# An LSTM, graph and attention kernel on one core: each engine gets its own written order of work for the whole run, and the eight banks of PSUM become one pool

## What was changed

The sorted list of pieces, the loop over passes and the fixed roles of the banks are gone. `ORDER` holds a literal list for PE, ACT, DVE, POOL and SP, each covering the whole run from first to last instruction. A word names group, kind and place: `3cA2/7` is group 3, gate product, unit A (a step of a chain), gate 2, in PSUM bank 7. On DVE a cell is five or six separate words: a (input), f (forget), d (sum), u (hidden), i (high half), j (low half), and the list interleaves the words of the two chains; e is an exponential or its remainder, s a score, m a mix, y, b, x the first norm, B, r the second. A semaphore's value for each wait is counted from these lists, and a product waits for whatever emptied its bank last. The LSTM weights and biases come already transposed from the host, and PE no longer transposes them; ACT and DVE split them from SBUF. The one wait for all small loads at the start becomes one wait for each input where it is first used. No operation changes its engine; POOL has one 128x4 multiplication more in each second norm (32 in all).

```diff
+BANKS = 8
 I_, F_, G_, O_ = range(4)
 
 
+UNITS = [(1, 0, b // CB, b % CB, QB, T) for b in range(0, GB, QB)]
+UNITS += [(p, t, c, 0, CB, T // p) for p in range(2, MAX_SKIP + 1) for t in range(p) for c in range(CHAINS)]
+LAST = [len(UNITS) - CHAINS + c for c in range(CHAINS)]
...
+ORDER = {
+    "PE": """
+        0g00/0 0g10/1 0g01/2 0g11/3 0g02/4 0g12/5 0g03/6 0g13/7 0cA0/0 0g20/1 0cA2/2 0g30/3 0cA3/4 0g21/5 0g31/6
+        0g22/7 0cB0/0 0g32/1 0g23/2 0cB2/3 0g33/4 0cB3/5 0cC0/6 1g00/7 0cC2/0 1g10/1 0cC3/3 1g01/2 1g11/5 0cE0/4
+        0cD0/6 0cE2/7 0cD2/0 0cE3/3 0cD3/1 1g02/2 1g12/5 1g03/4 0cG0/6 0cF0/7 0cG2/0 0cF2/3 0cG1/1 0cF3/2 0cG3/4
...
+        1cR1/4 1cU1/7 1cR3/2 1cU3/1 0h2/6 0m00/5 0m01/0 0e10/4 0e11/7 2cA0/3 0e12/2 1cT0/1 1o1/6 2cA2/4 1cT2/7
...
+        7cT3/3 6m20/0 6e30/6 7o0/7 7o1/1 6e31/2 6m21/5 6e32/3 6e33/6 7cV0/0 7cV2/7 7cV1/1 7cV3/2 7t0/3 7t1/6
+        7q0/0 7k0/7 7v0/1 7q1/2 7k1/4 7v1/3 6m30/6 7o2/7 7o3/5 6m31/4 7t2/6 7k2/7 7q2/2 7s00/5 7t3/0 7s10/4
...
+    "DVE": """
+        0g00 0g10 0w00 0P 0g02 0g12 0w01 0l0 0l1 0w11 0w02 0g20 0w12 0aA 0g30 0w03 0uA 0iA 0g22 0jA 0w13 0g32 0z
+        0l2 0aB 0M 0l3 1g00 0uB 0aC 0iB 1g10 0jB 0uC 0iC 0jC 0aE 0aD 1g02 0uE 0uD 0iE 0iD 0jE 0jD 1l0 1g12 0aG
...
+    "SP": """
+        1i0 1i1 1i2 1i3 2i0 2i1 2i2 2i3 3i0 3i1 1y0 3i2 1y1 1y2 3i3 1y3 0q0 0k0 0q1 0k1 4i1 4i0 0h1 0h0 0h2 0h3
...
+        6h0 5s2 6h1 6h2 6h3 5s3 6s0 7k0 7q0 6s1 7q1 7h0 7k1 6s2 7h1 6s3 7h2 7s0 7h3 7s1 7s2 7s3
+    """,
 }
...
+SEQUENCE = {engine: [item for item, _ in words(engine)] for engine in ORDER}
+BANK = {item: int(bank) for item, bank in words("PE")}
...
+BEFORE = {}
+_held = {}
+for _item in SEQUENCE["PE"]:
+    BEFORE[_item] = _held.get(BANK[_item])
+    _held[BANK[_item]] = _item
+
+
+def bank_emptied(*item):
+
+    last = BEFORE[item]
+    if last is None:
+        return None
+    g, kind, at = last[0], last[1], last[2:]
+    if kind == "g":
+        q, k = at
+        sem, last = (("graph_u", last), ("graph_h", last), ("graph_u", last), ("graph_lo", (g, "l", q)))[k]
+    elif kind == "o":
+        sem, last = "y_done", (g, "y", *at)
+    else:
+        sem = EMPTIED[kind]
...
-        ps_gate = pb("ps_gate", [P, GATE_BANKS, W], F32)
-        ps_score = pb("ps_score", [P, HEADS, T], F32)
-        ps_expo = pb("ps_expo", [P, HEADS, T], F32)
-        ps_mix = pb("ps_mix", [P, MIX_BANKS, W], F32)
-        ps_graph = pb("ps_graph", [P, W], F32)
+        ps = pb("ps", [P, BANKS, W], F32)
...
+        def run(engine, pieces):
+            for g, kind, *at in SEQUENCE[engine]:
+                pieces[kind](g, *at)
...
+            sp.dma_start(wg[:, 0, :], wg0).then_inc(wg_in[0], 16)
+            sp.dma_start(adj_t[:], adj_turned).then_inc(adj_t_in, 16)
...
-            pe.wait_ge(small_in, 16 * SMALL)
-            pe.wait_ge(consts_done, CONSTS)
-            pe.wait_ge(prep_dve, 1)
-            pe.transpose(ps_expo[:, 0, 0:NW], b_sum[:], ident[0:NW, 0:NW]).then_inc(prep_mm, 1)
-            pe.wait_ge(prep_dve, PREP_DVE)
-
-            def weights(g, n):
-
-                pe.wait_ge(lstm_in[n], 16)
-                if n >= GATE_BANKS:
-
-                    pe.wait_ge(split_done, n - GATE_BANKS + 1)
-                for c in range(4):
-                    mm = pe.transpose(ps_gate[:, n % GATE_BANKS, c * P:(c + 1) * P], w_raw[:, 4 * n + c, :], ident[:])
-                mm.then_inc(weights_mm, 1)
+
...
-                own = f"graph_evac{q % 2}"
-
-                if k > 0:
-                    pe.wait_ge(S[own], after(own, (q, k - 1), g))
-                elif not (isinstance(g, int) and g == 0) or q >= 2:
-                    pe.wait_ge(S[own], before(own, (q, 0), g))
-
-                order = order_of("graph_mm", g)
-                i = order.index((q, k))
-                other = f"graph_evac{1 - q % 2}"
-                if i == 0 and not (isinstance(g, int) and g == 0):
-                    pe.wait_ge(S[other], before(other, order_of(other, g)[0], g))
-                elif not (isinstance(g, int) and g == 0) and order[i - 1][0] % 2 != q % 2:
-                    q_, k_ = order[i - 1]
                 if k == 0:
+                    if g == 0:
+                        pe.wait_ge(wg_in[0], 16)
                     pe.wait_ge(x_in_done[q], g * 16 + 16)
+                elif k == 1:
+                    if g == 0:
+                        pe.wait_ge(adj_t_in, 16)
+                    pe.wait_ge(S["graph_u"], after("graph_u", g, "g", q, 0))
+                elif k == 2:
+                    if g == 0:
+                        pe.wait_ge(wg_in[1], 16)
+                    pe.wait_ge(S["graph_h"], after("graph_h", g, "g", q, 1))
+                else:
+                    pe.wait_ge(S["graph_u"], after("graph_u", g, "g", q, 2))
+                bank_free(g, "g", q, k)
...
+            def gate_mm(g, u, i):
+                p, t, c = UNITS[u][:3]
+                if i == I_:
+                    if p == 1:
+                        pe.wait_ge(S["graph_lo"], after("graph_lo", g, "l", u))
+                    else:
+
+                        pe.wait_ge(S["hidden_lo"], after("hidden_lo", g, "j", unit_before(u)))
+                    if g == 0:
+                        for which in range(2 if t else 1):
+                            pe.wait_ge(S["w_lo_done"], after("w_lo_done", 0, "w", which, p - 1))
...
-                if q % (CB // QB) == 0:
-                    pe.wait_ge(S["hidden_lo"], after("hidden_lo", (q * QB // CB, LAST), g))
-                if in_graph_bank(g, q):
-                    if q > 0:
-                        pe.wait_ge(S["y_done"], after("y_done", q - 1, g))
-                else:
-                    if q == 0 or in_graph_bank(g, q - 1):
-
-                        pe.wait_ge(S["gate_act"], after("gate_act", (CHAINS - 1, LAST, gates_of(LAST)[-1]), g))
-                    if q >= GATE_BANKS and not in_graph_bank(g, q - GATE_BANKS):
-                        pe.wait_ge(S["y_done"], after("y_done", q - GATE_BANKS, g))
+                if g == 0:
+                    pe.wait_ge(consts_done, CONSTS)
+                pe.wait_ge(S["hidden_lo"], after("hidden_lo", g, "j", LAST[q * QB // CB]))
...
+            def weights(g, i, p):
+
+                act.wait_ge(lstm_in[i, p], 16)
+                act.activation(w_hi[:, i, 4 * p:4 * p + 4, :], w_raw[:, i, 4 * p:4 * p + 4, :], ACT.Copy,
+                               scale=1.0 if (i, p) == (0, 0) else 0.5).then_inc(S["w_hi_done"], 1)
...
+                    if n == "2":
+                        pool.wait_ge(S["rstd_done" + n], after("rstd_done" + n, g, piece, q))
+                        pool.tensor_tensor(offset[:, cut], minus_mean[:, i, cut], rstd[:, i, cut],
+                                           ALU.mult).then_inc(S["offset_done" + n], 1)
...
+    for name in ("L0_gnn_Wih", "L0_gnn_Whh"):
+        laid[name] = laid[name].transpose(0, 2, 1)
+    for name in ("L0_gnn_bih", "L0_gnn_bhh"):
+        laid[name] = laid[name].reshape(4 * MAX_SKIP, D).T
```

More of the change, by code:

```diff
@@ L45 @@
 VW = HD + 1
-GATE_BANKS = 3
-MIX_BANKS = 2
+BANKS = 8
 I_, F_, G_, O_ = range(4)
[L51 to L104, removed]
[4 rows of a table removed]
[L109 to L131, removed]
-}
@@ L135, in pieces_of @@
[L135 to L160, removed]
@@ L163, in plan @@
[L163 to L201, removed]
-    if END in kinds and TAIL in kinds:
-        assert at[TAIL, ("norm1", 0)] > at[END, ("mix", NQ - 1, 1)]
-        assert all(at[TAIL, ("mix", q, 0)] > at[END, ("out", q + 2)] for q in range(2))
-    return order
@@ L298 @@
-EARLY = {_sem: sum(kind == TAIL and _sem in dict(signals(piece)) for kind, piece in CLOSING[:_CELL_END])
-         for _sem in ("mix_mm", "score_mm", "expo_mm")}
-def bank_of(sem, banks, key, g):
-    n = order_of(sem, g).index(key)
-    if not isinstance(g, int) or g < NG - 1 or n < EARLY[sem]:
-        return n % banks, n - banks
-    turn, extra = n - EARLY[sem], 1
-    place = turn % (banks + extra)
-    if turn < extra:
-        return banks, None
-    if turn < banks + extra:
-        return (EARLY[sem] + place - extra) % banks, EARLY[sem] + place - extra - banks
-    return (banks if place < extra else (EARLY[sem] + place - extra) % banks), n - banks - extra
+UNITS = [(1, 0, b // CB, b % CB, QB, T) for b in range(0, GB, QB)]
@@ new lines, in words @@
+def words(engine):
+    for word in ORDER[engine].split():
+        item, _, bank = word.partition("/")
+        at = tuple(ord(x) - ord("A") if x.isupper() else int(x) for x in item[2:])
+        yield (int(item[0]), item[1], *at), bank
+SEQUENCE = {engine: [item for item, _ in words(engine)] for engine in ORDER}
+BANK = {item: int(bank) for item, bank in words("PE")}
+SIGNALS = {
+    "PE": {"g": ["graph_mm"], "c": ["gate_mm"], "o": ["turned_mm"], "t": ["mix_mm"], "q": ["mix_mm"], "k": ["mix_mm"],
+           "v": ["mix_mm"], "s": ["score_mm"], "h": ["mix_mm"], "e": ["expo_mm"], "m": ["mix_mm"]},
```

(183 more changed lines are left out.)

768 lines of the change are left out of this document (419 added, 349 removed), and 4 rows, old and new, of the table PACE.

## The computation

```python
h = relu(einsum('ts,bsh->bth', adj, x @ Wg0 + bg0))
h = relu(einsum('ts,bsh->bth', adj, h @ Wg1 + bg1))
for p in range(1, MAX_SKIP + 1):
    nw = T // p
    wins = h[:, :nw * p, :].reshape(B * nw, p, H)
    last = lstm_last(Wih[p - 1], Whh[p - 1], bih[p - 1], bhh[p - 1], wins)
    h = h.at[:, arange(nw) * p + (p - 1), :].set(last.reshape(B, nw, H))
x = layernorm(x + h)
q, k, v = split_heads(x @ W)
attn = softmax(einsum('bhid,bhjd->bhij', q, k) / sqrt(32) + where(adj == 0, -inf, 0))
x = layernorm(x + merge_heads(einsum('bhij,bhjd->bhid', attn, v)))
```

## Baseline

| | before |
|---|---|
| time, median of 3 runs | 1117.21 us |
| time of the profiled execution | 1115.65 us |
| its span in the profile | 1113.8 us |
| PE (matmul) busy | 903.5 us, 81% |
| DVE busy | 914.3 us, 82% |
| ACT busy | 592.4 us, 53% |
| POOL busy | 383.4 us, 34% |
| granted TensorE clock, mean | 0.933 of full speed |
| chain that ended last, by engine | DVE 36%, PE 33%, SP's queue 9%, POOL 8%, ACT 6% |
| load of x_in, issue to landing | 3.1 us from SP, 5.5 us from ACT |

### Profiler output for the unedited kernel

One profiled execution on the slowest core, in us unless ns is written; L12 is line 12 of the kernel. 1 busy time (PEld: TensorE's weight loads), 2 busy tenths in 40 slices (PEclk: granted clock), 3 DMA queues, 4 the chain that ended last, 5 costly groups with the idle time before them and its releaser, 6 DMA issues.

```text
span 1113.8 us, 21315 instructions
## 1 busy us (share of the span) xinstructions
PE 903.5 (81%) x7889; PEld 640.7 (58%) x7889; DVE 914.3 (82%) x2030; ACT 592.4 (53%) x1130; POOL 383.4 (34%) x781
## 2 busy tenths in 40 slices
PE   5899899878988798887898789977998879875653
PEld 4657556755566556664576556765566635554332
DVE  3777897889888988889988998879888889888545
ACT  2766665537655475455655376544764556552311
POOL 3000401563026700465015630357004660266146
PEclk9999999989999899999999899999999989996765
DMA  7100132003210123002220123101220013100311
GB/s 197 34 19 1 46 78 69 12 22 87 76 37 21 57 76 77 11 12 66 76 68 12 35 79 80 29 21 38 77 57 12 11 48 89 37 21 20 80 35 39
DMA packets 88852, 54.68 MB, mean 49 GB/s; under 512 B 10000, under 2 KB 88752, under 8 KB 88752
## 3 DMA queue, kind: packets, MB, share of 16 engines
q1 hardware_dynamic: 86640, 52.28, 17.6%
q10 hardware_dynamic: 2112, 1.05, 0.3%
HBM read 19.48 MB, written 8.39 MB: 25 GB/s over the span
## 4 chain that ended last, share of the span: by engine, by line
DVE 36%; PE 33%; SPq 9%; POOL 8%; ACT 6%; issue 6%; DMA 2%; POOLq 0%; DVEq 0%
SPq L541 8%; DVE hidden L970 5%; PE ps_gate L707 4%; PE ps_gate L709 4%; PE ps_gate L708 4%; PE ps_gate L712 3%; PE ps_gate L714 3%; DVE stats L999 3%; PE ps_gate L713 3%; DVE result L1016 3%; DVE state_hi L978 3%; DVE row_max L1037 2%; DVE cell L951 2%; DVE run_lo L980 2%; POOL prob_lo L612 2%
## 5 line engine op out<-in xcount | busy, mean ns | idle before, releaser
L869 ACT ACTIVATE gate<-ps_gate,bias_half 128x512 f32<-128x512 f32 (+2 forms) x448 | 251.7, 562 | 173.6 <-PE ps_gate L714 117.9
L612 POOL TENSOR_TENSOR prob_lo<-prob_t 128x512 f16<-128x512 f32 x128 | 138.4, 1088 | 443.4 <-ACT prob_t L895 443.2
L707 PE MATMUL ps_gate<-state_hi,w_hi 128*128 128x256 f16 (+2 forms) x528 | 166.6, 316 | 7.7 <-DVE run_lo L980 5.9
L709 PE MATMUL ps_gate<-state_lo,w_hi 128*128 128x256 f16 (+2 forms) x528 | 166.4, 315 | 0.0
L708 PE MATMUL ps_gate<-state_hi,w_lo 128*128 128x256 f16 (+2 forms) x528 | 166.4, 315 | 0.0
L877 ACT ACTIVATE tanh_c<-cell 128x256 f32<-128x256 f32 (+2 forms) x176 | 89.9, 511 | 104.8 <-DVE cell L962 57.7
L970 DVE SCALAR_TENSOR_TENSOR hidden<-gate,tanh_c 128x256 f32<-128x256 f32 (+2 forms) x176 | 103.3, 587 | 33.4 <-ACT tanh_c L877 31.9
L712 PE MATMUL ps_gate<-run_hi,w_hi 128*128 128x256 f16 (+2 forms) x384 | 120.3, 313 | 0.0
L713 PE MATMUL ps_gate<-run_hi,w_lo 128*128 128x256 f16 (+2 forms) x384 | 119.8, 312 | 0.0
L714 PE MATMUL ps_gate<-run_lo,w_hi 128*128 128x256 f16 (+2 forms) x384 | 119.5, 311 | 0.0
L869 ACT ACTIVATE gate<-ps_gate,bias 128x256 f32<-128x256 f32 (+2 forms) x176 | 100.4, 571 | 33.4 <-PE ps_gate L714 32.3
(11 more groups left out here) (167 smaller groups left out, 2335.0 us busy)
## 6 DMA issues: line engine op xcount, KB each, us to landing
y<-in_x SPq DMA_DIRECT2D x32, 256.0 KB, 3.0
query_stack<-query_hi SPq DMA_DIRECT2D x128, 64.0 KB, 2.1
key_stack<-key_hi SPq DMA_DIRECT2D x128, 64.0 KB, 2.1
out<-result SPq DMA_DIRECT2D x32, 256.0 KB, 2.3
x_in<-in_x_t SPq DMA_DIRECT2D x28, 256.0 KB, 3.1
query_stack<-query_lo SPq DMA_DIRECT2D x64, 64.0 KB, 2.1
key_stack<-key_lo SPq DMA_DIRECT2D x64, 64.0 KB, 2.1
x_in<-in_x_t ACTq DMA_DIRECT2D x4, 256.0 KB, 5.5
```

Source lines behind the costliest of these rows:

```text
L612: pool.tensor_tensor(prob_lo[:, b, :, :], prob_t[:, b, :, :], prob_hi[:, b, :, :], ALU.subtract).then_inc(S["prob_lo_done"], 1)
L707: pe.matmul(o, w_hi[:, w, :], columns(src_hi, c, s), start=True, stop=False)
L709: mm = pe.matmul(o, w_hi[:, w, :], columns(src_lo, c, s), start=False, stop=t == 0)
L869: act.activation(gate[:, c, i, 0:n], gate_bank(g, c, s, i), ACT.Tanh, bias=bc[:, w:w + 1], scale=scale).then_inc(S["gate_act"], 1)
```

## Measured

Change in run time: -2.8%.

The kernel after the change takes 1084.29 us (median of 4 runs, 1082.48 to 1088.2), against 1116.62 us before beside it. The ratio is 0.9721, 95% interval 0.9678 to 0.9763: about 32 us faster, where 77 us were forecast. From the page of the profile after: busy time, share of the span and instructions; then the chain of work that ended last, by engine and by line.

A forecast was written before the change was run, and what follows sets the result against it. DVE and PE were taken to bound the kernel together, neither full, with only idle time to win: 1117 - 50 (middle) - 12 (start) - 15 (end) = 1040 us, range 1003 to 1088 us.

The forecast's parts named there:

- idle time in the middle: From 40 to 950 us, about 120 us of DVE idle time, of which 50 us were expected to go.
- start: First product near 6 us, not after a load landing at 11.6 us, and 3.5 us of transposes gone: about 12 us.
- end: Last group's attention waits for 48 stacking DMAs, 31 us in all; SP's new list issues many earlier: about 15 us.
- can win only idle time: Whole kernel: almost all DVE and PE work stays, so gains come only from idle time at start, middle and end.
- three waits: Middle: DVE waits 19.2 us for tanh and 13.2 us for rstd, PE 36.3 us for its one score bank.
- SP's serial issuing: End: 48 stacking DMAs issued one after another from 1035 us at 0.65 us each, 31 us in all.
- The rival: Whole run: a fixed list fits real durations badly, engines stand while other entries are ready; 1135 us, chance of slower 0.09.

## Review

### Why the prediction was right in direction and wrong in size

The forecast was 1040 us, as 1117 - 50 (idle time in the middle) - 12 (start) - 15 (end). Measured are 1084.3 us, a gain of 32 us. The direction was right and the time is in the stated range, but less than half of the gain came. The step that failed is the middle: 50 us of idle time were to go there, and none went. The middle became about 14 us shorter, and that by work of DVE that takes less time, which the prediction had ruled out.

**The main cause of the gain** is the order in which DVE now does the steps of the two LSTM chains. An operation that needs its neighbour's result starts 0.13 us later than one that doesn't, and the new list puts work of the other chain between. DVE's busy time fell from 914.3 to 866.0 us, with next to the same operations; about 35 of these 48 us are neighbours that overlap more. With only the two half-splits of each hidden state put back in a row, the kernel took 1127.4 us: 43.2 us more, which is more than the whole gain. So without this interleaving the rest of the change, the new wait of the next paragraph included, is a loss of about 11 us against the kernel before. The prediction said the change "can win only idle time" on DVE; that step was wrong. It took the busy time of DVE as fixed work, though part of it hangs on the order of the operations.

**The main cause of the shortfall** is a new wait. Queries and keys are stacked by 48 small copies for each group, all issued by SP one after another at 0.64 us each, 24 for a pair of quads. In the old order the first score of a pair came 3.0 to 7.9 us after its last copy had landed, and no score in the middle waited for one. The new lists put the 24 copies of the second pair mostly right behind those of the first and bring PE to the scores before the copies are there, and it stood still there for 46.8 us between 170 and 950 us, up to 8.4 us at a time. With two thirds of these copies left out in six groups, the new kernel took 1026.1 us, 58.2 us less; the old kernel with the same cut took 1116.0 us, no change. With the bytes kept and a third more issues in the same six groups it took 1140.9 us. The 58.2 us are more than the waits. About the rest is PE's clock: after the longest wait it ran at 0.50 of full speed (1.2 GHz) and started a gate product every 0.21 us instead of every 0.11 us, and with the copies left out its busy time for the same products fell from 894.0 to 881.1 us.

**Middle, forecast 50 us.** The prediction named three waits and expected 50 us of about 120 us of DVE's idle time to go with them. They did go: PE's 36.3 us before scores for their one bank to none, DVE's 13.2 us for rstd to 5.2 us, its 19.2 us for tanh to 4.7 us. The mistake was to add up waits that vanish, and not to ask what PE would reach sooner. PE's idle time from 170 to 950 us was 116.8 us (780 less 663.25 busy) and is 116.5 us (780 less 663.50). DVE's rose there from 102.6 to 128.4 us. What is left for the middle is about 14 us (32 less 7 and 11), and it is not idle time: DVE's shorter busy time is what the runs show for it. SP's serial issuing was in the prediction, with its price, but only as a cost at the end of the run; the same 48 issues stand in every group.

**Start, forecast 12 us.** Measured about 7 us: the last half state of the first group's graph layers starts at 29.5 us instead of 36.8 us. PE begins at 4.3 us, sooner than the 6 us assumed, but DVE's first operation waits until 9.05 us for the load of the biases. The prediction followed the first product and not what has to come behind it. Its parts don't add up to 12 us either: a first product at 6 instead of 11.6 us and 3.5 us of transposes make about 9 us.

**End, forecast 15 us.** Measured 11.4 us, from the last hidden state to the end (98.4 to 87.0 us). The term was about right. Issuing still stands on this path: with the last group's copies cut too the kernel was 12.4 us faster again.

**The rival**, that a fixed list fits real durations badly so that an engine stands before an entry while others are ready, was given 1135 us and a small chance. Its mechanism is what happened to PE at the scores, while gate products were ready. It did not make the kernel slower because DVE's interleaving paid for it: with the half-splits back in a row the kernel was slower than before. That the time fell at all rests on a gain that the prediction had not counted; in this the right direction is luck.

What stays open: how the remaining gain splits between own lists and pooled banks. They were not run apart; the gone wait for the score bank is only read from the trace. A repair that keeps every copy (another queue, or scores later in PE's list) was not tried either.

### What to carry to other kernels

When a new order takes waits off an engine, price what that engine reaches next, in every group and not only at the end: a serial queue of small DMA issues is an engine with its own busy time, and 24 issues at 0.64 us are 15 us between "ready" and "landed". Don't read the busy time of a vector engine as fixed: two independent chains interleaved operation by operation were worth 43 us here. And a wait on PE of several us costs more than itself when the clock falls behind it.
